# A transformer block on eight cores: bank sharing, priorities and planned times of the last stage

### What is the reference?

```python
def ffn(x):                                  # per token
    s = x @ Win + bin_                       # 512 -> 64
    h = relu(s[..., None] * W1 + b1)         # 64 -> 64 x 16
    g = einsum('btmh,mh->btm', h, W2) + b2
    return g @ Wout + bout                   # 64 -> 512

x = x + 0.5 * ffn(layernorm(x))
x = x + attention(layernorm(x))              # causal, rotary, 16 heads, output projection Wproj
x = x + 0.5 * ffn(layernorm(x))
```

### What was edited?

Projections and turns of all groups share banks 0, 3 and 6, and every other step of the last stage shares 1, 2, 4 and 5, in the order of issue. The list of wishes has group 0, then 3, 2, 1, and `early` last. The planned times are other numbers, and a whole projection is planned with all its twelve products. The products for maxima beside the first stage begin one projection sooner. The spare products and their wait begin with the first step behind the last unit. Arithmetic and buffers in SBUF stay as they are.

```diff
--- before.py
+++ after.py
@@ -1281,7 +1281,9 @@
-FINAL_TENSOR_TIME = {"early": 1.95, "proj": 0.65, "turn": 0.22, "inputs": 1.3, "hidden": 0.11, "inner": 0.92, "out": 0.87}
+FINAL_TENSOR_TIME = {"early": 1.95, "proj": 0.65, "turn": 0.44, "inputs": 1.52, "hidden": 0.23, "inner": 1.1, "out": 0.54}
+
+FINAL_WISH = ["final0", "final3", "final2", "final1", "early"]
 SPARE_COLUMNS = {"turn": GTOK, "inputs": GTOK, "hidden": FTOK, "inner": GTOK, "out": GTOK}
@@ -1298,12 +1300,7 @@
 def final_banks(step):
-    turned = step[0] in ("proj", "turn")
-    if step[1] == FG - 1 and step[0] != "early":
-        return (3, 6) if turned else (4, 5)
-    if step[1] == FG - 2 and turned:
-        return (0, 6)
-    return (0,) if turned else (1, 2)
+    return (0, 3, 6) if step[0] in ("proj", "turn") else (1, 2, 4, 5)
 def final_steps(f):
@@ -1317,7 +1314,7 @@
-LOAD_AT, BESIDE_AT, BESIDE_PACE = (KG - 2, "qkv", 0, 1), (KG - 2, "qkv", 1, 2), 1.1
+LOAD_AT, BESIDE_AT, BESIDE_PACE = (KG - 2, "qkv", 0, 1), (KG - 2, "qkv", 0, 2), 1.1
 LEAD, PACE, SLACK, TOGETHER, FLUSH = 64, 1.0, 0.0, 0.3, 1.0
 LOAD_EARLY_AT, LOAD_SECOND_AT = (KG - 1, "qkv", 0, 1), (KG - 1, "turn_qk", HALVES - 1)
@@ -1328,9 +1325,9 @@
     LOADED = 14.5
     RELOADED = 10.0
     HOP = {"pe": 0.28, "act": 0.16, "dve": 0.15, "pool": 0.15}
-    FREED = 61.0
+    FREED = 60.0
     BEHIND = 2.5
-    LANDED = {(0, 1, 0): 30.0, (0, 1, 1): 64.0, (0, 1, 2): 77.0, (1, 0, 3): 90.0, (1, 1, 3): 105.0}
+    LANDED = {(0, 1, 0): 28.0, (0, 1, 1): 57.0, (0, 1, 2): 71.0, (1, 0, 3): 84.0, (1, 1, 3): 98.0}
     SWITCH = 0.11
     def __init__(self):
@@ -1509,7 +1506,7 @@
         elif kind == "last_split":
             f = x[1]
             ready = self.at("divide", NHG - 1, f // EARLY_FROM, FT * (f % EARLY_FROM))
-            done = self.hold("dve", self.hold("act", ready, 0.27), 0.35)
+            done = self.hold("dve", self.hold("act", ready, 0.41), 0.35)
         elif kind == "bias":
             done = self.hold("pool", 0.0, 2.5)
         elif kind == "stats":
@@ -1522,11 +1519,13 @@
             self.last_stage = True
             banks = final_banks(x)
             self.final_uses[banks] = self.final_uses.get(banks, 0) + 1
-            pe = self.matmul(kind, ready, FINAL_TENSOR_TIME[kind])
+            whole = kind == "proj" and x[1] < EARLY_FROM
+            pe = self.matmul(kind, ready, FINAL_TENSOR_TIME[kind] + (FINAL_TENSOR_TIME["early"] if whole else 0.0))
             if kind in ("turn", "inputs"):
-                done = self.hold("dve", self.hold("act", pe, 0.27), 0.33)
+                done = self.hold("dve", self.hold("act", pe, 0.45), 0.42)
             else:
-                done = self.hold("act" if kind in ("hidden", "inner") else "dve", pe, 0.35 if kind == "hidden" else 0.6)
+                done = self.hold("act" if kind in ("hidden", "inner") else "dve", pe,
+                                 {"hidden": 0.46, "inner": 0.47}.get(kind, 0.65))
             self.final_banks[bank] = done
         self.done[x] = done
         if kind in ("chunk", "rows"):
@@ -1595,7 +1594,7 @@
             continue
         assert ready, [s[:1] for s in streams.values()]
         behind = chunks < LEAD + PACE * n_chunks * done / whole
-        wish = ["rows"] + (["top", "main", "early"] + finals if behind else ["main", "early"] + finals + ["top"])
+        wish = ["rows"] + (["top", "main"] + FINAL_WISH if behind else ["main"] + FINAL_WISH + ["top"])
         now = clock.now["pe"]
         if out and out[-1][0] in NARROW and streams["main"] and streams["main"][0][0] in NARROW \
                 and ready["main"] <= now + TOGETHER:
@@ -1624,6 +1623,7 @@
 def projection_and_last(nc, sem, att, steps, consts, ps, w, x_mid, yt_all, y_den, memory, out):
+    uses_in_units = sum(x[0] in FINAL_TENSOR_TIME for x in steps[:steps.index(("take", *UNITS[-1]))])
     others = ("bias", "split", "last_split", "w_proj", "stats", "norm")
     steps = [x for x in steps if x[0] in others or x[0] in FINAL_TENSOR_TIME]
     count, nth = {}, {}
@@ -1644,7 +1644,7 @@
         last_in[bank_of[x]] = x
     behind_main = next(x for x in uses if bank_of[x] >= LAST_BANKS[0])
-    first_spare = next(x for x in uses if x[0] in SPARE_COLUMNS)
+    first_spare = next(x for n, x in enumerate(uses) if n >= uses_in_units and x[0] in SPARE_COLUMNS)
     ident, sel, win, b_in, w1, b1, w2, b2, w_out = (consts[n] for n in (
         "ident", "sel", "win", "b_in", "w1", "b1", "w2", "b2", "w_out"))
@@ -1749,7 +1749,7 @@
         if step == first_spare:
             pe.wait_ge(att["inverted"], att["inverses"])
-        if kind in SPARE_COLUMNS and (kind not in ("out",) or x[1] == 0):
+        if use_at[step] >= use_at[first_spare] and kind in SPARE_COLUMNS and (kind != "out" or x[1] == 0):
             spare_product(pe, SPARE_COLUMNS[kind])
         if before[step]:
             taken_from(pe, before[step])
```

### What does the profiler show before the change?

The page is one execution under the profiler, slowest core; times in us unless marked ns, Lnnn a source line. Parts: engine busy times, 40 slices in busy tenths (PEclk is TensorE's granted clock), DMA queues, the critical chain, the costliest instruction groups (busy, mean ns, idle before and its releaser), DMA issues.

```text
span 620.5 us, 9152 instructions; the slowest of 8 cores (614.9 to 620.5 us)
## 1 busy us (share of the span) xinstructions
PE 566.6 (91%) x3340; PEld 354.5 (57%) x3340; DVE 420.7 (68%) x1022; ACT 282.2 (45%) x609; POOL 256.3 (41%) x143
## 2 busy tenths in 40 slices
PE   1787999998898988989999989999999999997996
PEld 1534776767777865555446644465444553485763
DVE  4876888658447687878668676686866839458441
ACT  2426134321211022547646566565664678711643
POOL 0180314143161368606654395634666487110000
PEclk9968999999898998889999979999899999999998
DMA  7912033524585538999001940019500070000011
GB/s 189 303 40 98 35 102 98 191 69 128 153 218 122 161 102 235 154 235 190 3 1 31 255 124 0 1 27 237 146 1 2 1 255 1 1 2 2 0 69 68
DMA packets 49692, 62.75 MB, mean 101 GB/s; under 512 B 4304, under 2 KB 31952, under 8 KB 49584
## 3 DMA queue, kind: packets, MB, share of 16 engines
q1 hardware_dynamic: 49568, 61.79, 36.9%
q10 hardware_dynamic: 80, 0.39, 0.5%
HBM read 39.63 MB, written 22.64 MB: 100 GB/s over the span
## 4 chain that ended last, share of the span: by engine, by line
PE 72%; DVE 10%; ACT 9%; issue 3%; DMA 3%; POOL 2%; SPq 1%; ACTq 0%; DVEq 0%; POOLq 0%
PE ps L463 15%; PE ps L1108 12%; PE ps L1134 12%; PE ps L1151 10%; PE ps L1171 5%; PE ps L1767 3%; ACT s_probs L1209 3%; POOL f_products L377 2%; PE ps L410 2%; PE ps L451 2%; DMA s_q<-q_t 2%; ACT s_hid L1847 2%; PE ps L443 2%; ACT f_hid L534 1%; PE ps L422 1%
## 5 line engine op out<-in xcount | busy, mean ns | idle before, releaser
L1209 ACT ACTIVATE s_probs<-ps 128x512 f32<-128x512 f32 (+3 forms) x384 | 162.0, 502 | 65.9 <-PE ps L1134 61.1
L1236 DVE TENSOR_REDUCE s_chunk_max<-ps 128x1 f32<-128x512 f32 x192 | 126.6, 684 | 54.1 <-PE ps L1108 53.9
L1074 POOL TENSOR_TENSOR s_sums<-s_probs 128x2048 f32<-128x2048 f32 (+1 forms) x26 | 111.4, 4283 | 74.2 <-ACT s_probs L1209 38.0
L1108 PE MATMUL ps<-s_k,s_q 96*128 96x512 f32 (+1 forms) x320 | 121.5, 431 | 5.5 <-ACT s_probs L1209 1.6
L1134 PE MATMUL ps<-s_q,s_k 106*128 106x512 f32 (+3 forms) x384 | 121.1, 382 | 4.6 <-ACT s_probs L1209 2.7
L463 PE MATMUL ps<-f_w_mm,f_xt 128*128 128x512 f32 x480 | 120.1, 402 | 1.7 <-DVE f_projected L648 1.1
L377 POOL TENSOR_TENSOR f_products<-f_projected,f_rope 128x512 f32<-128x512 f32 x48 | 60.6, 1292 | 126.5 <-DVE f_projected L651 79.2
L463 PEld LDWEIGHTS ps<-f_w_mm,f_xt 128*128 128x128 f32 x480 | 90.8, 192 | 23.3 <-DVE f_xt L616 1.9
L1134 PEld LDWEIGHTS ps<-s_q,s_k 106*128 106x128 f32 x384 | 71.1, 195 | 38.4 <-ACT s_probs L1209 23.7
L1108 PEld LDWEIGHTS ps<-s_k,s_q 96*128 96x128 f32 x320 | 60.3, 196 | 47.7 <-ACT s_probs L1209 15.6
L1233 DVE CUSTOM_DVE_ANT_0 ps<-ps,s_masks_bf 128x256 f32<-128x256 f32 (+1 forms) x128 | 70.7, 563 | 16.3 <-PE ps L1108 15.9
(11 more groups left out here) (102 smaller groups left out, 663.4 us busy)
## 6 DMA issues: line engine op xcount, KB each, us to landing
s_k<-k_t SPq DMA_DIRECT2D x21, 512.0 KB, 11.5
k_t<-f_qk_parts SPq DMA_DIRECT2D x32, 256.0 KB, 3.4
s_q<-q_t SPq DMA_DIRECT2D x21, 256.0 KB, 14.0
q_t<-f_qk_parts SPq DMA_DIRECT2D x16, 256.0 KB, 2.9
v_all<-f_projected SPq DMA_DIRECT2D x4, 1024.0 KB, 6.6
s_v<-v_all SPq DMA_DIRECT2D x8, 512.0 KB, 15.2
f_x_sb<-in_x SPq DMA_DIRECT2D x3, 1024.0 KB, 6.2
f_projected<-in_w_qkv SPq DMA_DIRECT2D x4, 768.0 KB, 13.4
```

The lines of the kernel that those rows point to most:

```text
L1074: eng.tensor_tensor(out, source, probs[:, tile_at[x] % PROB_SLOTS, :, c0:], ALU.add)\
L1108: mm = pe.matmul(bank[:, 0:width], q_sb[a][0:3 * DH, h, row:row + P], k_sb[a][0:3 * DH, h, GTOK * c:GTOK * c + width], start=True, stop=True)
L1209: act.activation(probs[:, tile % PROB_SLOTS, h, c0:GTOK], ps[:, bank_of["st", hg, g, t, h], c0:GTOK], ACT.Exp)\
L1236: dve.tensor_reduce(largest, scores, AX_X, ALU.max).then_inc(max_free, 1)
```

### What were the times without the change?

| what | value |
|---|---|
| median of 3 runs | 624.18 us (622.78 to 627.35) |
| the profiled execution's own time | 622.31 us |
| its span, slowest core (all cores) | 620.5 us (614.9 to 620.5) |
| PE (TensorE matmul) busy | 566.6 us, 91% |
| DVE (VectorE) busy | 420.7 us, 68% |
| ACT (ScalarE) busy | 282.2 us, 45% |
| POOL (GpSimd) busy | 256.3 us, 41% |
| first matmul of the last stage (L1767) | 545.06 us |
| chain that ended last, by engine | PE 72%, DVE 10%, ACT 9%, issue 3%, DMA 3% |

### Faster or slower?

Faster: a run takes 2.9% less time than it did.

The changed kernel takes 606.73 us (median of 4 runs, 604.43 to 609.17) beside 624.18 us for the kernel before on the same chip (median of 3 runs, 622.78 to 627.35). The ratio is 0.9712, with a 95% interval of 0.9643 to 0.9781: about 18 us faster, outside the range that was given.

What follows compares the result with a forecast made beforehand. The prediction took TensorE to bound the kernel nearly everywhere, held up by its partners in the last stage. Its terms summed to 4 to 5.5 us off 624.2 us: 619.3 us predicted, range 614.0 to 624.0 us.

Steps and rivals of the forecast that it cites:

- the products for maxima: First stage: the sooner start moves three or so short products into its gaps; up to 0.5 us, as likely nothing.
- `hidden`: Last stage: four banks in place of two against four waits for ScalarE's `s_hid` (1.1 us); about 1 us back.
- the tail: End of last stage, one group alone: another order may let a second fill it; counted 0.5 to 1 us.
- The start of the last stage: From 560 to 575 us: group 0 first, `early` last and three banks win 2.5 to 3 of 3.8 us.
- The way to the other side: Last stage: groups 1 and 2 end one behind the other; main stage: maxima order costs a little; about 627 us.

### Why was the prediction wrong?

The direction was right; 4 to 5.5 us were forecast and 18 us came. The measured outcome has two causes. The replanned last stage gives 10.5 us: with it alone the kernel took 613.65 us against 625.77 us (ratio 0.98), and its last stage fell from 70.8 to 60.3 us. The products for maxima, replanned with earlier landings, give about 7 us: with them alone the ratio was 0.9884, and the main stage fell from 300.4 to 293.6 us.

Two terms of the forecast failed, by about the same amount: the products for maxima, and `hidden` with the tail of the last stage.

**The products for maxima were counted at up to 0.5 us and gave 7.3 us.** The prediction looked at the first stage's gaps, where a sooner start moves a few short products. That part was right: with the sooner start alone the ratio was 0.9971 (0.994 to 1.0002). But the diff also lowers the planned landings of operands, and with them the greedy plan sets 53 products for maxima ahead of the first transposed score in place of 48. In the kernel before, TensorE ran out of work between the first and the second unit near 272 us: it waited 1.1 us for the parts of the row maxima and 1.3 us for their copy by ScalarE, and then ran at half clock. With the new landings these waits and the half clock are gone. From the first transposed score to the first unit's end (the copy at L1218) the mean of the eight cores was 38.3 us before and 31.8 us after, which is 6.5 of the 7.3 us; with the sooner start but the old landings it was 37.6 us. Those waits stood in the trace of before; the rows that the prediction went by begin at 560 us.

**The start of the last stage was about right.** The prediction put VectorE's late statistics as the cause and counted 2.5 to 3 us of the 3.8 us in which TensorE idled from 560 to 575 us. All these waits are gone, and a new wait of 1.7 us for ScalarE came behind the first group's `hidden` steps, so about 2.1 us are left as gain. From the first projection to the first `turn` the time fell from 22.8 to 18.1 us, but that says too much: 12 of the projection's products, 2.7 us of work, moved behind the first `turn`. One statement under this step was wrong: the 36 products of `early` did not all come first; the plan of before had group 2's, then a projection of group 0, then group 3's.

**The rest of the last stage was mis-sized: `hidden` at 1 us and the tail at 0.5 to 1 us.** About 8.4 of the 10.5 us are left for these two terms. The prediction priced `hidden` by the waits, where ScalarE's `s_hid` holds only 1.1 us. That view counts whole gaps. A step with its spare product takes 0.24 us where nothing holds it, as here in the changed kernel (timeline of TensorE):

```profile
578.66 0.28 PE L1787 MATMUL ps<-s_s_parts,s_sel 128*128 128x256 f32 x1
578.78 0.28 PE L1736 MATMUL ps<-s_w_proj 128*128 128x256 f32 x1
578.90 0.28 PE L1787 MATMUL ps<-s_s_parts,s_sel 128*128 128x256 f32 x1
```

Before, groups 1 and 2 each went through their eight steps alone at 0.52 us. By this pace TensorE lost some 2 x 8 x (0.52 - 0.24) = 4.5 us there (an estimate), most of it inside longer matmul records and under spare products. Now group 1's steps stand between turns of other groups, and part of group 3's between two `out`, so that at the end of the stage only the last steps go at ScalarE's pace, and that pace is 0.46 us with four banks. And as TensorE no longer rests ahead of it, the last group's `inner` takes 1.00 us instead of 1.93 us. On the slowest cores the last stage fell from 71.5 to 60.3 us. TensorE's listed waits fell from 6.8 to 1.7 us. In the last 16 us the granted clock lacked 16 x (1 - 0.89) = 1.8 us of full speed before, in the last 10 us after it lacks 0.4 us. The 4.7 us that remain are in no list of waits; that they are the held-up `hidden` steps fits the estimate, and no run shows it separately. The Trainium skill, page "TensorE: Matmul & The Clock Gate", section "What's actually happening", names two states of this clock, 1.2 and 2.4 GHz; the trace agrees, with 0.50 as the lowest granted clock of a 4 us stretch and 1.00 as the highest.

**Banks, order and planned times do not add up term by term.** The prediction priced them separately. With the new banks alone the last stage took 66.3 us; with new banks and new times but the old order, 66.1 us; with new banks and new order but the old times, 67.6 us; with all three, 60.3 us. The banks let two groups end together, and with the banks alone the part behind the first `turn` fell from 48.1 to 39.7 us. Only order and times together bring group 0's statistics forward: the old times planned a whole projection at 0.65 us though it has twelve products, and VectorE then came to group 0's statistics 15.9 us into the stage, not 9.1 us.

**The way to the other side did not happen.** It had groups 1 and 2 one behind the other at the end. That is how the kernel before ended. The new plan ends with groups 3 and 2 together: group 3 has buffers of its own, and its projection waits for `early`, the last of the wishes, so it does not run ahead of group 1.

What is not shown: whether the earlier landings need the sooner start, since they were only run with it; whether the five products ahead of the first score are enough, or the changed order behind them has a share; and how the 7.3 us split between idle time and half clock.

### What carries over to other kernels?

When a plan made ahead of time is changed, ask of every constant in it which order comes out, and look at the places where one unit ends and the next needs a result: a plan that does five short products earlier was worth 7 us, since it removed a wait and the half clock behind it. Price a loop that passes banks between engines by its pace per step against its pace unheld, 0.52 against 0.24 us here, and not by the waits, which showed 1.1 us. When a stage is cut at a mark, count the work on each side of it before the parts of two plans are compared: 2.7 of 4.7 us were only moved. A model that understates one producer's time is enough to put a slow engine's long work in the wrong place: the same banks and wishes took 67.6 us with the old planned times and 60.3 us with the new.

### What was not expected of the hardware?

A short rest can be paid twice. The waits near 272 us are 2.4 us, and the clock lacks another 3.4 us of full speed behind them; in the last stage with the old planned times it lacks 3.4 us from 563.8 to 573.8 us. It isn't always so. In the kernel before TensorE was idle for 3.8 of the 15 us from 560 us, and the granted clock stayed at 1.00; in the changed kernel the one wait of 1.7 us left it at 1.00 too. These runs don't show what tells the two cases apart, so the price of a wait is read from the granted clock behind it. The Trainium skill, page "TensorE: Matmul & The Clock Gate", section "HAM oscillation — how this bites in real kernels", tells of a clock that falls behind waits on DMA; near 272 us the waits are on VectorE and ScalarE, and the granted clock fell to 0.50 behind them.

The PSUM banks are the other half. The page "PSUM — Partial Sum Buffer" of the Trainium skill, section "PSUM bank collisions raise a hardware error", says that the chip doesn't hold one engine back while another is in a bank, so the kernel must hand each bank over by a wait. No run here leaves such a wait out. What the traces show is how much of the handover the number of banks leaves visible: with two banks ScalarE took a `hidden` step every 0.52 us, and with only the banks changed, to four, eleven in a row took 0.46 us each.
